# A two-layer attention and expert kernel: weight pieces in parts, roots by logarithm and exponential, and a new head of the second attention

## What was changed

- Weight pieces: ACT makes WHI in two halves, at offsets 5 and 6 of a piece; DVE makes WLO in four quarters at offsets 6 to 9 (before: one operation each, at 5 and 7).
- Roots: ACT computes the logarithm and then exp(-0.5 x) in place of a square root, into rn; DVE's reciprocal is gone.
- Head: for batch 0, ACT writes the HI plane from PSUM and DVE the LO plane (before: ACT to QF, then both on POOL). The projections come in the order 0, 2, 1, 3, and the planes are stored in two halves. Of the first 12 staging loads, ACT's queue issues 6. One memset of 16-bit elements is done as 32-bit elements.
- Batch 1: the two matmuls of each q projection stand two tiles apart, and ACT's first hT copy waits for batch 0's last projection.

```diff
+            QORDER = [0, 2, 1, 3]
...
-                                sp.wait_ge(w_low, k)
+                                sp.wait_ge(w_low, 4 * k)
...
+                        if n == slot(-7, 0):
+                            sp.wait_ge(blo, 2)
+                            sp.dma_start(planes_d[0, 0, 0:2 * CH:2].rearrange("u p t -> p u t"), HI[:, 0:2 * CH:2, :]).then_inc(pl_first, 16)
+                            sp.dma_start(planes_d[0, 1, 0:2 * CH:2].rearrange("u p t -> p u t"), LO[:, 0:2 * CH:2, :]).then_inc(pl_first, 16)
+                        if n == slot(-6, 0):
+                            sp.wait_ge(blo, 4)
+                            sp.dma_start(planes_d[0, 0, 1:2 * CH:2].rearrange("u p t -> p u t"), HI[:, 1:2 * CH:2, :]).then_inc(pl_stored, 16)
+                            sp.dma_start(planes_d[0, 1, 1:2 * CH:2].rearrange("u p t -> p u t"), LO[:, 1:2 * CH:2, :]).then_inc(pl_stored, 16)
...
-                            sp.wait_ge(pl_stored, 32 * b + 32)
+                                sp.wait_ge(pl_first, 32)
+                            else:
+                                sp.wait_ge(pl_stored, 32 * b + 32)
...
+                            for par in range(2 if k > 0 else 1):
+                                for dst, q, key in staging(k, par):
...
+                    act.preload_act_table_set("natural_log_exp_and_others")
                     for n in range(BEGIN, END):
-                        k = at_piece(n, 5)
-                        if k is not None:
-                            act.wait_ge(wst_loaded, 16 * (k + 1))
-                            if k >= 1:
-                                act.wait_ge(w_stored, 32 * k)
-                            act.activation(WHI, WST, ACT.Copy, scale=SCALE).then_inc(w_high, 1)
+                        for half in range(2):
+                            k = at_piece(n, 5 + half)
+                            if k is not None:
+                                if half == 0:
+                                    act.wait_ge(wst_loaded, 16 * (k + 1))
+                                    if k >= 1:
+                                        act.wait_ge(w_stored, 32 * k)
+                                cols = slice(PIECE // 2 * half, PIECE // 2 * (half + 1))
+                                act.activation(WHI[:, cols], WST[:, cols], ACT.Copy, scale=SCALE).then_inc(w_high, 1)
...
+                        if n == slot(-3, 1):
+                            act.wait_ge(stg_set, 4)
+                            act.wait_ge(pl_first, 32)
+                            for dst, q, key in staging(0, 1):
+                                act.dma_start(STQ[dst:dst + D, 0, 1, :, :], q).then_inc(staged[0], 16)
+                                act.dma_start(STK[dst:dst + D, 0, :, :], key).then_inc(staged[0], 16)
...
-                            act.activation(sd[:, 0, :], mv[:, 0, :, 1], ACT.Sqrt, bias=epsc[:, :]).then_inc(sd1, 1)
+                            act.activation(sd[:, 0, :], mv[:, 0, :, 1], ACT.Ln, bias=epsc[:, :]).then_inc(ln1, 1)
+                            if b >= 1:
+                                act.wait_ge(xn1, NT * b)
+                            act.wait_ge(ln1, b + 1)
+                            act.activation(rn[:, 0, 0, :], sd[:, 0, :], ACT.Exp, scale=-0.5).then_inc(sd1, 1)
...
+                                if b == 0:
+                                    act.activation(HI[:, i, :], src[:, :], ACT.Copy,
+                                                   scale=float(D) ** -0.5 if i < CH else 1.0).then_inc(bhi, 1)
+                                    continue
...
+                            if kind == "q" and at_batch(n - 2, step, t) == 1:
+                                pe.matmul(bank[nth["q", i, 1] % 2][:, :], WQ[:, 1, i * P:(i + 1) * P], hT[:, 1, 1, :],
+                                          start=False, stop=True).then_inc(bank_full, 1)
...
+                                if b == 1:
+                                    pe.matmul(dst[:, :], WQ[:, 0, i * P:(i + 1) * P], hT[:, b % 2, 0, :], start=True, stop=False)
+                                    continue
...
-                        chain(dve.reciprocal(rn[:, which, 0, :], sd[:, which, :]))
...
-                            dve.memset(STK[96:128, :, :, :], SHIFT).then_inc(stg_set, 1)
-                        k = at_piece(n, 7)
-                        if k is not None:
-                            dve.wait_ge(w_high, k + 1)
-                            dve.scalar_tensor_tensor(WLO, WST, SCALE, WHI, ALU.mult, ALU.subtract).then_inc(w_low, 1)
+                            dve.memset(STK[96:128, :, :, :].rearrange("p g q t -> p (g q t)").bitcast(F32), SHIFT_PAIR).then_inc(stg_set, 1)
+                        for j, u in enumerate(QORDER):
+                            if n == slot(-8 + j // 2, 3 + 4 * (j % 2)):
+                                dve.wait_ge(bhi, j + 1)
+                                dve.scalar_tensor_tensor(LO[:, u, :], bank[nth["q", u, 0] % 2][:, :], float(D) ** -0.5 if u < CH else 1.0,
+                                                         HI[:, u, :], ALU.mult, ALU.subtract).then_inc(blo, 1)
+                                dve.wait_ge(blo, j + 1)
+                                dve.engine_nop().then_inc(bank_out, 1)
+                        for part in range(4):
+                            k = at_piece(n, 6 + part)
+                            if k is not None:
+                                dve.wait_ge(w_high, 2 * k + part // 2 + 1)
+                                cols = slice(PIECE // 4 * part, PIECE // 4 * (part + 1))
+                                dve.scalar_tensor_tensor(WLO[:, cols], WST[:, cols], SCALE, WHI[:, cols], ALU.mult, ALU.subtract).then_inc(w_low, 1)
```

More of the change, by code:

```diff
@@ L12 @@
+import struct
 from contextlib import ExitStack
@@ L845, in build @@
             SHIFT = 256.0
+            SHIFT_PAIR = struct.unpack("<f", struct.pack("<ee", SHIFT, SHIFT))[0]
             RT = NT // 2
@@ L893, in build @@
             var1 = sem("var1")
+            ln1 = sem("ln1")
+            ln2 = sem("ln2")
             sd1 = sem("sd1")
@@ L900, in build @@
             blo = sem("blo")
+            pl_first = sem("pl_first")
             pl_stored = sem("pl_stored")
@@ L959, in piece_of, with staging @@
                 return a["L0_ffn_W2"][e].rearrange("(k p) c -> p k c", p=P)[:, rows * half:rows * (half + 1), :], 2, at
-            USES = [("h", 0, -11, 0), ("h", 1, -11, 4), ("q", 0, -8, 1), ("q", 1, -8, 5), ("q", 2, -7, 1), ("q", 3, -7, 5),
+            def staging(k, par):
+                views = []
+                for jj, planes in [(0, (0, 0)), (1, (0, 1)), (2, (1, 0))]:
+                    q, key = [planes_d[k // 2 % 2, planes[qk], CH * qk + k % 2].rearrange("(hh r d) t -> r d hh t", r=2, d=D)[par]
+                              for qk in range(2)]
+                    views.append((64 * par + D * jj, q, key))
+                return views
+            USES = [("h", 0, -11, 0), ("h", 1, -11, 4), ("q", 0, -8, 1), ("q", 2, -8, 5), ("q", 1, -7, 1), ("q", 3, -7, 5),
                     ("v", 0, -2, 0), ("v", 1, -2, 4), ("y", 0, 18, 2), ("y", 1, 18, 6), ("w", 0, 19, 4), ("w", 1, 20, 0),
                     ("m", 0, 23, 0), ("m", 1, 23, 4), ("l", 0, 24, 7)]
+            QORDER = [0, 2, 1, 3]
             nth = {}
@@ L995, in _ @@
                             w, plane, at = piece_of(k)
-                            sp.wait_ge(w_low, k + 1)
+                            sp.wait_ge(w_low, 4 * (k + 1))
                             sp.dma_start(wp_d[plane, :, at:at + PIECE], WHI).then_inc(w_stored, 16)
@@ L1009, in _ @@
                                              shift_d[g % 2, :, TP * par:TP * par + TP, :].rearrange("r (q i) t -> r q (i t)", q=2)).then_inc(shifted[g % 2], 16)
+                        if n == slot(-7, 0):
[6 more added lines that the diff above has]
+                            sp.dma_start(planes_d[0, 1, 1:2 * CH:2].rearrange("u p t -> p u t"), LO[:, 1:2 * CH:2, :]).then_inc(pl_stored, 16)
                         b = at_batch(n, -6, 0)
-                        if b is not None:
+                        if b is not None and b >= 1:
                             if b >= 2:
@@ L1057, in _ @@
                                 pool.memset(STQ[:, :, :, :, :].rearrange("p g r q t -> p (g r q t)").bitcast(F32), 0.0).then_inc(stg_set, 1)
[L1058 to L1061, removed]
+                        for j, u in enumerate(QORDER):
+                            b = at_batch(n, -8 + j // 2, 4 + 3 * (j % 2))
+                            if b is not None and b >= 1:
+                                if j == 0:
+                                    if b == 1:
+                                        pool.wait_ge(pl_first, 32)
                                     pool.wait_ge(pl_stored, 32 * b)
@@ L1064, in _ @@
                                 pool.tensor_copy(HI[:, u, :], QF[:, u, :]).then_inc(bhi, 1)
-                                pool.wait_ge(bhi, 4 * b + u + 1)
```

(16 more changed lines are left out.)

## The program it belongs to

```python
h = _layernorm(x, ln1_g, ln1_b)
q = (h @ Wq).reshape(Bb, Ss, H, Dh)     # k, v likewise; 16 heads of 16
scores = jnp.einsum('bqhd,bkhd->bhqk', q, k) / jnp.sqrt(jnp.float32(Dh))
attn = jax.nn.softmax(scores, axis=-1)
ctx = jnp.einsum('bhqk,bkhd->bqhd', attn, v).reshape(Bb, Ss, Dd)
x = x + ctx @ Wo
m = _layernorm(x, ln2_g, ln2_b)
...
probs = jax.nn.softmax(xt @ Wg, axis=-1)
wts, idx = jax.lax.top_k(probs, K)      # K = 2 of 8 experts
h1 = jax.nn.gelu(jnp.einsum('td,edf->etf', xt, W1) + b1[:, None, :])
ye = jnp.einsum('etf,efd->etd', h1, W2) + b2[:, None, :]
```

## Baseline

| | before |
|---|---|
| median time | 2214.91 us |
| profiled execution, its own time / its span | 2219.42 us / 2217.5 us |
| busy, share of the span: PE, DVE, ACT, POOL | 81%, 71%, 62%, 26% |
| second attention: first / last score matmul starts | 1005.6 / 1616.0 us |
| PE, DVE, ACT busy from 1050 to 1300 us | 229.2, 168.7, 160.0 of 250 us |
| PE, DVE, ACT busy from 1300 to 1600 us | 256.1, 205.2, 191.9 of 300 us |
| granted clock of PE from 1050 to 1300 / 1300 to 1600 us | 0.97 to 1.00 / 0.86 to 1.00 |

### Profiler output for the unedited kernel

How to read it: one execution, slowest core, us unless ns; L and a number is a source line. 1 busy time by engine, 2 the same in 40 slices (tenths; PEclk the granted TensorE clock), 3 DMA queues, 4 the chain that set the end, 5 groups by cost and what they waited for, 6 DMA issues and landing times. The chain is left out here.

```text
span 2217.5 us, 38421 instructions
## 1 busy us (share of the span) xinstructions
PE 1799.8 (81%) x12161; PEld 1093.2 (49%) x12162; DVE 1569.2 (71%) x3459; ACT 1385.3 (62%) x2644; POOL 584.2 (26%) x617
## 2 busy tenths in 40 slices
PE   4588888888888887867899998798883699999990
PEld 2355555555555554533234333333233588888870
DVE  3599899999899998756766667666736555555547
ACT  1398889898889899933666666666661233333333
POOL 5232324242424241131111221211111233333320
PEclk9699999899999999988999999998995799999995
DMA  1221212121212121012111134434346411111116
GB/s 53 67 77 39 78 36 80 37 80 37 79 37 79 37 69 46 25 40 61 35 49 35 58 99 131 144 120 129 120 134 257 171 47 47 47 45 45 41 35 230
DMA packets 142985, 170.62 MB, mean 77 GB/s; under 512 B 27233, under 2 KB 123698, under 8 KB 140786
## 3 DMA queue, kind: packets, MB, share of 16 engines
q1 hardware_dynamic: 135010, 149.59, 21.9%
q0 software_dynamic: 6816, 18.62, 2.7%
q10 hardware_dynamic: 1008, 0.54, 0.1%
HBM read 104.55 MB, written 64.09 MB: 76 GB/s over the span
## 5 line engine op out<-in xcount | busy, mean ns | idle before, releaser
L1291 DVE TENSOR_REDUCE NM<-sP 128x1 f32<-128x512 f32 x512 | 332.5, 684 | 181.0 <-PE sP L1169 178.4
L1101 ACT ACTIVATE PT<-tP 128x512 f32<-128x512 f32 x512 | 286.5, 602 | 202.1 <-PE tP L1180 201.2
L475 ACT ACTIVATE YZ<-YZ,gsc 128x512 f32<-128x512 f32 (+3 forms) x512 | 294.3, 616 | 0.0
L1555 ACT ACTIVATE H<-hP,B1T 128x256 f32<-128x256 f32 (+1 forms) x312 | 121.3, 454 | 255.7 <-PE hP L1635 204.5
L459 ACT ACTIVATE XL<-mP 128x512 f32<-128x512 f32 (+1 forms) x384 | 219.8, 573 | 95.8 <-PE mP L551 64.4
L722 DVE CUSTOM_DVE_ANT_0 YZ<-SeP,YZ 128x512 f32<-128x512 f32 (+3 forms) x512 | 242.0, 485 | 45.3 <-PE SeP L541 27.8
L540 PE MATMUL SeP<-SMV,SST 128*128 128x512 f16 (+3 forms) x512 | 157.3, 318 | 116.1 <-DVE mn L722 114.5
L467 ACT ACTIVATE PTa<-tPa 128x512 f32<-128x512 f32 (+1 forms) x384 | 222.4, 579 | 17.1 <-PE tPa L572 14.8
L1169 PE MATMUL sP<-STK,STQ 112*128 112x512 f16 x512 | 206.3, 405 | 29.6 <-DVE NM L1291 19.4
L1180 PE MATMUL tP<-STQ,STK 114*128 114x512 f16 x512 | 200.4, 396 | 25.7 <-ACT PT L1101 25.3
L566 PE MATMUL tPa<-ident,YZ 128*128 128x128 f32 x1280 | 217.3, 287 | 4.4 <-ACT PTa L467 3.6
(11 more groups left out here) (325 smaller groups left out, 3850.5 us busy)
## 6 DMA issues: line engine op xcount, KB each, us to landing
X<-in_L_ffn_W SPq DMA_DIRECT2D x32, 512.0 KB, 4.2
weight_planes<-X SPq DMA_DIRECT2D x64, 256.0 KB, 2.4
SST<-planes_a_scratch SPq DMA_DIRECT2D x384, 32.0 KB, 1.8
SMV<-planes_a_scratch SPq DMA_DIRECT2D x384, 32.0 KB, 1.8
planes_a_scratch<-HI SPq DMA_DIRECT2D x64, 128.0 KB, 1.7
planes_a_scratch<-LO SPq DMA_DIRECT2D x64, 128.0 KB, 1.8
Y<-results_scratch SPq DMA_DIRECT2D x16, 512.0 KB, 8.8
STQ<-planes_scratch SPq DMA_DIRECT2D x96, 64.0 KB, 2.6
```

Of the source, the lines that this page charges most:

```text
L475: act.activation(w, w, ACT.Square, scale=gsc[:, b % 2, i, hh:hh + 1]).then_inc(hyp_ready, 1)
L1101: act.activation(PT[:, p % 4, par, kt, :], tP[x % 3][:, :], ACT.Exp).then_inc(exp_done, 1)
L1291: dve.tensor_reduce(NM[:, g % 2, col:col + 1], sP[n % 2][:, :], AX.X, ALU.max, negate=True).then_inc(max_done, 1)
```

## Expected

TensorE was taken to bound the second attention, losing short waits in a fixed engine order. Terms 5 + 1.5 + 9 + 9 - 5 = 19.5 us, taken as 17 because neighbouring waits fill part, gave 2198 us; range 2189 to 2208 us.

## Measured

The kernel needs nearly the same time, 0.35% less.

| | before | after |
|---|---|---|
| median time | 2211.15 us (9 runs, 2207.96 to 2215.45) | 2203.84 us (9 runs, 2198.31 to 2207.05) |
| ratio, 95% interval | | 0.9965, 0.995 to 0.998 |
| profiled execution, its own time / its span | 2219.42 / 2217.5 us | 2205.53 / 2203.8 us |
| second attention begins (first WQ load issued) | 972.12 us | 973.26 us |
| first score matmul, from there | 33.5 us | 27.9 us |

The change makes the kernel 0.35% faster, 7.7 us of 2211 (4.4 to 11). Before ran at 2211.15 us here and at 2214.91 us ahead of the change, from which the forecast was counted.

What follows compares the result with a forecast made beforehand.

Steps and rivals of the forecast that it cites:

- the roots: Second attention: roots without table loads cut TensorE's waits for ACT; fifteen or sixteen giving back about 0.6 us each, 9 us.
- the pieces: Weight pieces beside the second attention: DVE quarters of about 0.35 us fit its free time; 0.3 us for each of 32, 9 us.
- the head: Start of second attention: first half staged earlier, but value matmuls hanging on batch 1's normalization move little; 5 us, not 8.
- its ramp: Ramp of the second attention: split projection matmuls of batch 1 gain 1 to 2 us, summed as 1.5.
- their late loads: Weight pieces: the last quarter comes two tiles later, so the next load starts some 2.4 us later; minus 5 us.
- the strongest way to a slower kernel: Late loads stall ACT about 1.5 us in most of 32 pieces, costing 45 us, ending near 2235 us; slower 0.05.

## Looking back

### Why the forecast of the whole was right and its parts were not

**The main cause of the outcome.** The change is 7.7 us faster because roots and head save far more than that and the cut weight pieces give much of it back. Alone on the kernel before, the roots by logarithm and exponential saved 18 us (14 to 22), the new head 8.6 us (6 to 12), and the pieces in parts cost 13.5 us (10 to 18). With the pieces whole again the changed kernel took 2189.6 us instead of 2203.8. Of the pieces, ACT's part in halves alone cost 10 us and DVE's in quarters alone 11 us.

**The sum.** The forecast was 2198 us, from 5 us for the head, 1.5 for its ramp, 9 for the roots, 9 for the pieces less 5 for their late loads. The time of 2203.84 us lies in the stated range, 2189 to 2208 us, but by luck, because two errors of opposite sign met: roots and head were put at 15.5 us where they are worth 23 together (2189.6 against 2212.5 us), and the pieces at plus 4 where they are minus 14. Of the 17 us forecast from 2214.91 us, the change itself gives 7.7, less than half; another 3.8 us are the kernel before, which ran at 2211.15 us in the comparison.

**The pieces, where a step failed.** It was that a quarter of DVE's operation fits into the 0.5 us that DVE has free in a tile of 1.19 us, while the whole one does not, and that this gives 9 us. Three things are wrong in it, of which the second is argued.
- A cut operation is not a fourth of a whole one. The quarter's median was 0.415 us (forecast 0.35) and its mean 0.466, so a piece took 1.84 us of DVE instead of 1.26 (some quarters took far longer than the median, up to 1.5 us); on ACT two halves took 1.26 us instead of 1.06.
- The free time is not spread evenly. TensorE makes scores in close pairs between long runs of value and projection matmuls, and DVE's pauses lie in those runs; the timeline with whole pieces shows DVE idle 1.46 us before one maximum and doing two or three in a row after it. I argued this from the timeline. The runs show only that spreading did not help: with the four quarters in one place the kernel took 2200.7 us, with the four spread out 2203.8, and TensorE's idle time ahead of scores, transposed scores and value matmuls was 63.4 and 62.3 us.
- A half of ACT's part makes DVE wait. With only that cut, DVE's wait for ACT's pieces rose from 32.9 to 41.0 us and the kernel took 2200.6 us.

The loss of 13.1 us from first to last score matmul appears in two parts: idle time of TensorE ahead of scores and value matmuls, most of it for DVE (44.6 to 60.5 us), that more than replaces the wait for ACT ahead of the transposed scores (12.2 to 1.8), and 8.2 us more for the same matmuls, beside a granted clock of 0.93 instead of 0.95.

**The late load, right in sign, wrong in size and place.** I charged 5 us for the load that starts two tiles later. With whole pieces and the load held back by nearly as much (it left 1.4 us later, 1.8 us later in the changed kernel), the kernel lost 2 us, within the noise. What the loads do cost is that SyncE issues them in order behind a piece's stores and at times behind twelve staging loads: with the loads on ACT's queue the kernel with whole pieces fell from 2189.6 to 2176.8 us. That cost was in the kernel before already (its loads, too, left up to 7.3 us after their buffer was free), and the forecast charged for what the change adds to it. It also named late loads as the strongest way to a slower kernel; a slower kernel does come of the pieces alone (2227.4 against 2212.5 us), but through the number of operations.

**The roots, right mechanism, term too small.** A root between exponentials stopped them for two table loads of 1.28 us and the root itself. I took 0.6 us for each of 15 or 16, but in the trace only eleven of the sixteen roots stand between exponentials. The saving is 18/11, about 1.6 us for each of these, or 1.2 us when the head is already changed (2203.1 to 2189.6 us): the count was too high and the price much too low. The trace bears this out: with the head changed, first to last score matmul fell from 600.2 to 586.6 us by the roots, and the idle time ahead of the transposed scores, which wait for ACT's exponentials, from 24.2 to 12.2 us.

**The head, right.** I put the first scores at 5 us earlier, not 8, because the value matmuls of batch 0 and not the staging set it. They came 5.6 us earlier than in the trace of before, and 4.3 us earlier than in two kernels with the old head (32.2 and 32.3 us, with the pieces or the roots changed alone); with all twelve loads on one queue they came only 0.3 us later again. The ramp, from the first scores to the first exponential, was too small a term: 5.9 us shorter in the trace where I had 1.5. The head alone shortened it from 30.6 to 24.9 us. The split of batch 1's projection matmuls is 3.2 us of it, by one trace; in the time of the kernel it was 0.6 us, within the noise. The rest was not taken apart.

### What to carry to other kernels

One kernel shows this much. In a pipeline where every engine walks one fixed order, cutting an operation to fit it into gaps is worth trying only if the gaps are where the pieces land and the next engine in the chain is not made to wait for the last piece; count the fixed time of each extra operation first. Remove what stops an engine altogether (table loads) and what queues behind unrelated transfers before splitting work that only delays it. And try the parts of a change one by one: a small net gain can hide one part that is better left out.

### What the runs showed of the hardware

- Fixed time of an operation: DVE's subtraction took 1216 ns (median) on 1024 columns and 415 ns on 256, so (1216 - 415) / 768 = 1.04 ns a column and about 148 ns fixed. ACT's copy took 1057 and 629 ns on 1024 and 512 columns, 0.84 ns a column and about 200 ns fixed. The Trainium skill, "VectorE: DVE Perf Modes", section "The TRN2 errata", says that operations from SBUF pay a fixed cost per instruction and advises tiles of 512 elements or more. The trace agrees with the first. The advice does not save the change: ACT's halves have 512 columns, and they cost this kernel 10 us.
- Table loads: 1283 ns each, and from the end of one exponential to the start of the next a root took 2.9 us with two of them (1156.47 to 1159.38 us in the trace of before). The Trainium skill, "ScalarE: Activation LUTs", section "What ACT_TABLE_LOAD costs", gives 1283 ns and a drain of 1380 ns more for each switch. The trace has the first and shows no pause of the second's size. Section "Table sets: the hidden batching unit" of the same page advises to batch activations by table set; the roots' 18 us agree with it.
- An engine issues its transfers in order: a load whose buffer was free at 1408.55 us left at 1412.61, behind six more staging loads and two stores at 0.47 us each, and with the 32 loads on another engine's queue the kernel took 13 to 16 us less. The Trainium skill, "DMA: Bandwidth & Descriptors", section "Issuing engines are not separate DMA queues", says that issuing from several engines only saves the time to initiate, which is usually small relative to the transfer. The trace agrees that it is this time, but it was not small here: twelve staging loads and two stores took SyncE 6.5 us to issue (1406.15 to 1412.61 us), and the loads saved 0.6% of the kernel.
